# Softmax weights transposed by VectorE and DMA block swaps instead of TensorE, in a self-attention kernel

## The edit

The two TensorE transposes of p and the four copies behind them go. ScalarE computes the exponential of the upper batch twice: once with the lower one into `probs`, and, a step later, straight into the upper diagonal block of a new buffer `p_diag`; GpSimd copies the lower batch's into the lower diagonal block. VectorE's transpose works within 32 x 32 blocks, so four DMAs for each pair of quads put the off-diagonal 32 x 32 blocks of each batch in swapped places, and one VectorE transpose of 128 x 512 then gives `diag_t`. p is no longer normalised: v gets a column of ones (129 columns in `attend`), which gives the row sums in PSUM, and VectorE takes their reciprocal and applies it while adding r, in four instructions, one for each tile, instead of one. `attend` goes from three steps behind to seven and stands between the projection and the product, `ev` has eight places instead of four, p four places of two quads each, and `p_diag` is cleared by GpSimd ahead of the loop.

```diff
--- before.py
+++ after.py
@@ -36,7 +36,8 @@
     W3 = 3 * P
     S = 32
     Q = P // S
-    XT_RING, EV_RING = 4, 4
+    XT_RING, EV_RING, PAIRS = 4, 8, 4
+    W = 2 * P + 1
 
     ROUND_A = 2
     ROUND_Z = (QUADS - 2) // U
@@ -65,14 +66,13 @@
         xt_lo = sb("xt_lo", [P, XT_RING, T * P], fp32r)
         mv_hi = sb("mv_hi", [P, 2, T, W3], fp32r)
         mv_lo = sb("mv_lo", [P, 2, T, W3], fp32r)
-        ev = sb("ev", [P, EV_RING, T, 2 * P])
+        ev = sb("ev", [P, EV_RING, T, W])
         scores = sb("scores", [P, 2, T, M])
         shifted = sb("shifted", [P, 2, T, M])
-        probs = sb("probs", [P, 2, T, M])
+        probs = sb("probs", [P, PAIRS, C, T, M])
+        p_diag = sb("p_diag", [P, PAIRS, C, T, 2, M])
         row_max = sb("row_max", [P, 2, T, 1])
-        row_sum = sb("row_sum", [P, 2, T, 1])
         row_inv = sb("row_inv", [P, 2, T, 1])
-        p_norm = sb("p_norm", [P, 2, T, M])
         diag_t = sb("diag_t", [P, 2, T, P])
         y_pre = sb("y_pre", [P, 2, T, D])
         y_out = sb("y_out", [P, SLOTS, C * T, D])
@@ -80,8 +80,7 @@
         w_ps = ps("w_ps", [P, 512])
         t_ps = ps("t_ps", [P, 512])
         prod = ps("prod", [P, T, 512])
-        pt_ps = ps("pt_ps", [P, 512])
-        att_ps = ps("att_ps", [P, 512])
+        att_ps = ps("att_ps", [P, T, 256])
 
...
@@ -160,17 +158,32 @@
                 sp.wait_ge(xt_ready, j + C)
                 load(c + SLOTS, s)
 
+            def swap(r):
+
+                s = r // C % PAIRS
+                for b in range(2):
+                    for a in range(2):
+                        to, of = b * M + a * S, b * M + (1 - a) * S
+                        sp.dma_start(p_diag[to:to + S, s, :, :, b, (1 - a) * S:(2 - a) * S]
+                                     .rearrange("p c t j -> p (c t) j"),
+                                     probs[of:of + S, s, :, :, a * S:(a + 1) * S].rearrange("p c t j -> p (c t) j"))\
+                          .then_inc(swapped[s], 16)
+
             def step(i, k, r):
                 if r % C == 0:
-                    j, kj, rj = at(i, k, r, -6)
+                    if exists(i) and exists(i + U):
+                        reload(k * SLOTS + r // C, i, r // C)
+                    j, kj, rj = at(i, k, r, -10)
                     if exists(j):
                         store(kj * SLOTS + rj // C, j, rj // C)
-                    if exists(i) and exists(i + U):
-                        reload(k * SLOTS + r // C, i, r // C)
+                elif exists(i - 3):
+                    sp.wait_ge(expanded, i - 1)
+                    sp.wait_ge(upper_ready, i - 1)
+                    swap((r - 3) % U)
 
...
@@ -213,45 +226,32 @@
                     last = pe.matmul(o, xl, mv_hi[:, r % 2, t], start=False, stop=True)
                 last.then_inc(prod_ready, 1)
 
-            def transpose_p(j, r):
-                pe.wait_ge(p_ready, j + 1)
-                if past(j, 1):
-                    pe.wait_ge(pt0_copied, j * 2)
-                    pe.wait_ge(pt1_copied, j * 2)
-                for h in range(2):
-                    last = pe.transpose(pt_ps[:, h * P:(h + 1) * P],
-                                        p_norm[:, r % 2, 2 * h:2 * h + 2].rearrange("p a b -> p (a b)"), ident[:])
-                last.then_inc(pt_ready, 1)
-
             def attend(j, r):
-                pe.wait_ge(pt0_copied, j * 2 + 2)
-                pe.wait_ge(pt1_copied, j * 2 + 2)
+                pe.wait_ge(pt_ready, j + 1)
                 if past(j, 1):
                     pe.wait_ge(y_added, j)
                 for t in range(T):
-                    last = pe.matmul(att_ps[:, t * D:(t + 1) * D], diag_t[:, r % 2, t],
-                                     ev[:, r % EV_RING, t, P:2 * P], start=True, stop=True)
+                    last = pe.matmul(att_ps[:, t, 0:D + 1], diag_t[:, r % 2, t],
+                                     ev[:, r % EV_RING, t, P:W], start=True, stop=True)
                 last.then_inc(att_ready, 1)
 
             def step(i, k, r):
-                if exists(i - 3):
-                    transpose_p(i - 3, (r - 3) % U)
                 if exists(i + 1):
                     project_t(i + 1, (r + 1) % U)
+                if exists(i - 7):
+                    attend(i - 7, (r - 7) % U)
                 if exists(i):
                     product(i, r, 0)
                     product(i, r, 1)
-                if exists(i - 3):
-                    attend(i - 3, (r - 3) % U)
-
-            run(pe, step, -1, QUADS + 3)
+
+            run(pe, step, -1, QUADS + 7)
 
         @block.scalar
         def _(act):
             for n, w in enumerate((Wr, Wv)):
                 act.dma_start(w_in[:, 2 + n, :], w).then_inc(rv_loaded, 16)
             act.wait_ge(zeros_ready, 2)
-            act.activation(probs[:, 0, 0, 0:1], diag_t[:, 0, 0, 0:1], ACT.Exp)
+            act.activation(probs[:, 0, 0, 0, 0:1], p_diag[:, 0, 0, 0, 0, 0:1], ACT.Exp)
             act.wait_ge(w_t_ready, 1)
             act.copy(w_t[:].rearrange("p a b -> p (a b)"), w_ps[:, 0:2 * P]).then_inc(w_t_copied, 1)
             act.wait_ge(g_ready, 1)
...
@@ -281,19 +281,16 @@
 
             def exponentials(j, r):
                 act.wait_ge(shift_ready, j + 1)
-                if past(j, 2):
-                    act.wait_ge(p_ready, j - 1)
-                act.activation(probs[:, r % 2], shifted[:, r % 2], ACT.Exp).then_inc(exp_ready, 1)
-
-            def copy_pt(j, r):
-                act.wait_ge(pt_ready, j + 1)
-                if past(j, 2):
-                    act.wait_ge(att_ready, j - 1)
-                for b in range(2):
-                    rows = slice(b * M, (b + 1) * M)
-                    act.copy(diag_t[rows, r % 2, 0:T:2, rows],
-                             pt_ps[0:M, 0:2 * P].rearrange("p (h c) -> p h c", h=2)[:, :, rows])\
-                       .then_inc(pt0_copied, 1)
+                if past(j, 2 * PAIRS):
+                    act.wait_ge(pt_ready, j - 2 * PAIRS + 1)
+                act.activation(probs[:, r // C % PAIRS, r % C], shifted[:, r % 2], ACT.Exp).then_inc(exp_ready, 1)
+
+            def upper_exponentials(j, r):
+                act.wait_ge(shift_ready, j + 1)
+                if past(j, 2 * PAIRS):
+                    act.wait_ge(pt_ready, j - 2 * PAIRS + 1)
+                act.activation(p_diag[M:, r // C % PAIRS, r % C, :, 1], shifted[M:, r % 2], ACT.Exp)\
+                   .then_inc(upper_ready, 1)
 
...
             def step(i, k, r):
-                if exists(i - 3):
-                    copy_pt(i - 3, (r - 3) % U)
+                if exists(i - 1):
+                    copy_scores(i - 1, (r - 1) % U)
+                if exists(i - 2):
+                    upper_exponentials(i - 2, (r - 2) % U)
                 if exists(i + 1):
                     round_t(i + 1, (r + 1) % U)
-                if exists(i - 4):
-                    rectify(*at(i, k, r, -4))
+                if exists(i - 1):
+                    copy_prod(i - 1, (r - 1) % U, 1)
+                if exists(i - 8):
+                    rectify(*at(i, k, r, -8))
                 if exists(i):
                     copy_prod(i, r, 0)
-                    copy_scores(i, r)
-                    copy_prod(i, r, 1)
                 if exists(i - 1):
                     exponentials(i - 1, (r - 1) % U)
 
-            run(act, step, -1, QUADS + 4)
+            run(act, step, -1, QUADS + 8)
 
         @block.vector
         def _(dve):
@@ -348,57 +347,55 @@
                 dve.wait_ge(scores_copied, j * 2 + 2)
                 dve.tensor_reduce(row_max[:, r % 2], scores[:, r % 2], AX.X, ALU.max).then_inc(max_ready, 1)
 
-            def sums(j, r):
-                dve.wait_ge(exp_ready, j + 1)
-                dve.tensor_reduce(row_sum[:, r % 2], probs[:, r % 2], AX.X, ALU.add).then_inc(sum_ready, 1)
+            def transpose_p(j, k, r):
+                dve.wait_ge(swapped[r // C % PAIRS], (k * (U // C // PAIRS) + r // (PAIRS * C) + 1) * 64)
+                if past(j, 2):
+                    dve.wait_ge(att_ready, j - 1)
+                dve.transpose(diag_t[:, r % 2].rearrange("p t m -> p (t m)"),
+                              p_diag[:, r // C % PAIRS, r % C].rearrange("p t b m -> p (t b m)")).then_inc(pt_ready, 1)
 
             def inverses(j, r):
-                dve.wait_ge(sum_ready, j + 1)
-                if past(j, 2):
-                    dve.wait_ge(p_ready, j - 1)
-                dve.reciprocal(row_inv[:, r % 2], row_sum[:, r % 2]).then_inc(inv_ready, 1)
-
-            def copy_pt(j, r):
-                dve.wait_ge(pt_ready, j + 1)
-                if past(j, 2):
-                    dve.wait_ge(att_ready, j - 1)
-                for b in range(2):
-                    rows = slice(b * M, (b + 1) * M)
-                    dve.tensor_copy(diag_t[rows, r % 2, 1:T:2, rows],
-                                    pt_ps[M:2 * M, 0:2 * P].rearrange("p (h c) -> p h c", h=2)[:, :, rows])\
-                       .then_inc(pt1_copied, 1)
```

(108 more changed lines are left out.)

## The computation

```python
q = jnp.einsum('bmd,de->bme', x, Wq)
k = jnp.einsum('bmd,de->bme', x, Wk)
v = jnp.einsum('bmd,de->bme', x, Wv)
r = jnp.einsum('bmd,de->bme', x, Wr)
scores = jnp.einsum('bme,bne->bmn', q, k)
alphas = jax.nn.softmax(scores, axis=2)
new_e = jnp.einsum('bmn,bne->bme', alphas, v)
return jax.nn.relu(r + new_e)
```

## The kernel as it stood

| | before |
|---|---|
| median of 3 runs | 1031.37 us (1030.96 to 1031.81) |
| profiled execution | 1030.67 us |
| its span | 1028.9 us |
| PE busy | 1009.3 us (98%) |
| ACT busy | 950.7 us (92%) |
| DVE busy | 895.2 us (87%) |
| POOL busy | 778.9 us (76%) |
| packets of the sync engine's DMA queue | 665,888, taking 66.1% of 16 engines' span |
| granted TensorE clock | 0.999 |

### Its profile

How to read it: one execution, slowest core, us unless ns; L and a number is a source line. 1 busy time by engine, 2 the same in 40 slices (tenths; PEclk the granted TensorE clock), 3 DMA queues, 4 the chain that set the end, 5 groups by cost and what they waited for, 6 DMA issues and landing times.

```text
span 1028.9 us, 27153 instructions
## 1 busy us (share of the span) xinstructions
PE 1009.3 (98%) x6404; PEld 971.5 (94%) x6404; DVE 895.2 (87%) x2053; ACT 950.7 (92%) x2308; POOL 778.9 (76%) x1031
## 2 busy tenths in 40 slices
PE   5999999999999999999999999999999999999996
PEld 4999999999999999999999999999999999999995
DVE  4888888888888888888888888888888888888886
ACT  3899999999999999999999999999999999999996
POOL 4777777777777777777777777777777777777773
PEclk9999999999999999999999999999999999999999
DMA  8567766766766676677667667766766776676642
GB/s 133 104 125 148 138 124 136 142 130 128 143 135 124 139 140 129 127 142 138 122 140 138 129 125 146 136 123 140 137 130 128 143 136 122 138 141 128 130 96 82
DMA packets 666193, 134.72 MB, mean 131 GB/s; under 512 B 534592, under 2 KB 666176, under 8 KB 666176
## 3 DMA queue, kind: packets, MB, share of 16 engines
q1 hardware_dynamic: 665888, 134.39, 66.1%
q10 hardware_dynamic: 288, 0.13, 0.0%
HBM read 67.37 MB, written 67.11 MB: 131 GB/s over the span
## 4 chain that ended last, share of the span: by engine, by line
PE 92%; issue 2%; DVE 2%; POOL 2%; ACT 2%; DMA 0%; POOLq 0%; SPq 0%; ACTq 0%; DVEq 0%
PE att_ps L232 21%; PE prod L213 17%; PE prod L211 16%; PE prod L212 16%; PE t_ps L194 6%; PE t_ps L195 5%; PE t_ps L196 5%; PE pt_ps L222 5%; POOL shifted L419 1%; DVE xt L345 1%; ACT mv_hi L264 1%; ACT diag_t L294 1%; DVE row_max L349 0%; POOL xt_lo L412 0%; DVE mv_lo L337 0%
## 5 line engine op out<-in xcount | busy, mean ns | idle before, releaser
L412 POOL TENSOR_TENSOR xt_lo<-xt,xt_hi 128x512 fp32r<-128x512 f32 x256 | 331.3, 1294 | 20.5
L213 PE MATMUL prod<-mv_hi,xt_lo 128*128 128x384 f32 x1024 | 346.8, 339 | 0.0
L211 PE MATMUL prod<-mv_hi,xt_hi 128*128 128x384 f32 x1024 | 345.6, 337 | 0.5 <-ACT scores L280 0.5
L212 PE MATMUL prod<-mv_lo,xt_hi 128*128 128x384 f32 x1024 | 344.4, 336 | 0.0
L419 POOL TENSOR_TENSOR shifted<-scores,row_max 128x256 f32<-128x256 f32 x256 | 157.0, 613 | 205.2 <-DVE row_max L349 205.0
L271 ACT COPY ev<-prod 128x512 f32<-128x512 f32 x512 | 298.3, 583 | 7.9 <-PE prod L213 1.7
L232 PE MATMUL att_ps<-ev,diag_t 128*128 128x128 f32 x2048 | 269.5, 274 | 3.3 <-DVE diag_t L367 2.3
L232 PEld LDWEIGHTS att_ps<-ev,diag_t 128*128 128x128 f32 x2048 | 264.6, 191 | 4.0 <-ACT diag_t L294 4.0
L375 DVE TENSOR_TENSOR y_pre<-att_ps,ev 128x512 f32<-128x512 f32 x256 | 176.8, 691 | 50.5 <-PE att_ps L232 43.3
L337 DVE TENSOR_TENSOR mv_lo<-t_ps,mv_hi 128x512 fp32r<-128x512 f32 x256 | 177.1, 692 | 37.2 <-ACT mv_hi L264 26.8
L211 PEld LDWEIGHTS prod<-mv_hi,xt_hi 128*128 128x128 f32 x1024 | 192.8, 188 | 12.9 <-issue 1.5
(11 more groups left out here) (29 smaller groups left out, 893.7 us busy)
## 6 DMA issues: line engine op xcount, KB each, us to landing
x_in<-in_r_x_dram SPq DMA_DIRECT2D x512, 128.0 KB, 3.3
out_dram<-y_out SPq DMA_DIRECT2D x128, 512.0 KB, 3.4
w_in<-in_L_rec_Wr_dram ACTq DMA_DIRECT2D x1, 64.0 KB, 2.1
w_in<-in_L_rec_Wq_dram SPq DMA_DIRECT2D x1, 64.0 KB, 2.3
w_in<-in_L_rec_Wv_dram ACTq DMA_DIRECT2D x1, 64.0 KB, 2.2
w_in<-in_L_rec_Wk_dram SPq DMA_DIRECT2D x1, 64.0 KB, 2.3
```

What stands on the lines that cost most here:

```text
L211: pe.matmul(o, xh, mv_hi[:, r % 2, t], start=True, stop=False)
L212: pe.matmul(o, xh, mv_lo[:, r % 2, t], start=False, stop=False)
L213: last = pe.matmul(o, xl, mv_hi[:, r % 2, t], start=False, stop=True)
L412: pool.tensor_tensor(xt_lo[:, r % XT_RING], xt[:, r % 2], xt_hi[:, r % XT_RING], ALU.subtract).then_inc(xt_lo_ready, 1)
```

## Forecast, written ahead of the run

TensorE and VectorE were taken as co-bound after the change: 256 x 3.8 us = 973 us, plus 27 us outside the steps and about 10 us, gave 1010 us of span, some 1012 us of time; forecast 1014 us, 988 to 1050.

## Timing with the edit

The kernel now needs 3.5% less time.

| | before | after |
|---|---|---|
| median | 1031.40 us (1030.96 to 1031.81, 4 runs) | 995.66 us (994.66 to 995.79, 4 runs) |
| ratio after / before | | 0.9651, 95% interval 0.9635 to 0.9668 |
| span of the profiled execution | 1028.9 us | 993.7 us |

A forecast was written before the change was run, and what follows sets the result against it.

The forecast's parts named there:

- 27 us outside the steps: Span before the change lying outside its 256 steps, given as 1029 less 256 x 3.92, and added to the sum.
- 10 us more for the ends: Start and drain: about 10 us for four more drain steps, one DMA trip and the larger clearing of p_diag.
- VectorE as a second bound of 3.75 to 3.9 us: Loop step: VectorE goes to about 3.67 us busy, 3.75 to 3.9 us with gaps at waits, co-bound with TensorE.
- +170 ns a step: VectorE's balance per quad: minus two 294 ns copies and a 420 ns sum, plus 701 ns transpose and 477 ns.
- TensorE bounds the loop before, and a step without the transposes takes 3.7 us: Loop step: dropping the transposes of p saves about 0.20 us a quad from 3.92 us; TensorE alone allows about 3.7.
- ScalarE near 3.7 us: Loop step: ScalarE swaps two copies for one exponential and stays near 3.7 us a quad.
- The swaps stay hidden: DMA queue: 131,072 more packets raise its 66% share to some 80 to 85%; with two steps' room, swaps mostly stay hidden.
- TensorE is busy for 98%: Kernel before: TensorE busy for 98% of the span, with nearly the whole chain of waits on it, so it bounds.

## Afterwards

### Why the prediction was wrong

It forecast 1014 us, 17 us less; the kernel took 995.66 us, 35.7 us less. The direction was right. The sum was 256 steps of 3.80 us, 27 us outside the steps, and 10 us more for the ends. Measured were 3.71 us, 29 us and 16 us: the steps took 24 us less than forecast, and what lies outside them 7 us more, so part of the miss was made up by another one. Two slips in the sum are small: 1029 less 256 x 3.92 is 25 us and not 27, and the sum ends at 1012 us where the forecast says 1014.

**The step that failed: VectorE as a second bound of 3.75 to 3.9 us.** The prediction took 895 us busy, added the mean durations of the new instructions, took off those of the old, and got +170 ns a step, 3.67 us busy. VectorE is busy for 3.42 us a step, 0.06 less than the 3.48 before, and stands idle for about 0.27 us of each step while it waits for ScalarE's rounding of t. With the four small instructions replaced by one addition, which leaves the normalisation out, VectorE had 0.37 us less work in each step, the step stayed at 3.71 us, and the time fell by 3.1 us, in the drain. So the 25 us that the prediction held back for VectorE (256 x 0.1) were not there. The arithmetic failed because a mean duration is not the time that an instruction holds its engine. Here is a part of a step of the old kernel's timeline, first ScalarE's rounding of t, then VectorE's instructions one behind the other:

```profile
501.02 0.59 ACT L264 CAST mv_hi<-t_ps 128x512 fp32r<-128x512 f32 x1
500.38 0.62 DVE L367 COPY diag_t<-pt_ps 64x128 f32<-64x128 f32 x2
501.03 0.42 DVE L353 TENSOR_REDUCE row_sum<-probs 128x4 f32<-128x256 f32 x1
501.48 0.18 DVE L359 RECIPROCAL row_inv<-row_sum 128x4 f32<-128x4 f32 x1
501.69 0.69 DVE L337 TENSOR_TENSOR mv_lo<-t_ps,mv_hi 128x512 fp32r<-128x512 f32 x1
```

The two copies that went, 294 ns each, held VectorE for 0.65 us, the sum for 0.45 us, and the one addition, from its start at 499.65 us, for 0.73 us. In the changed kernel the four small instructions last 344 ns each, more than the 292 ns assumed, and yet hold it for 1.05 us together (501.31 to 502.36), since each starts before the one ahead of it has ended; the added transpose lasts 670 ns and holds it for 0.59 us. So the balance is 1.05 - 0.73 + 0.59 - 0.65 - 0.45 = -0.19 us a step, where durations gave +0.17. (The busy time, which leaves out the short gaps between instructions, fell by 0.06 us.) Balances for a full engine are to be made from one start to the next.

**TensorE bounds the loop before, and a step without the transposes takes 3.7 us: right in size, and wrong as a consequence of the transposes alone.** The main cause of the outcome, 0.20 us less in each of 256 steps, is that TensorE, which set the step, lost its two transposes while a new order of instructions cut a ring of waits that lay right under it. With nothing but the transposes taken out of the old kernel it took 1028.8 us against 1031.4 us, a gain of 2.6 us where 0.2 us a step promise over 50. Right under TensorE's 3.91 us lay a ring of waits of 3.88 us a step: ScalarE's rounding of t, VectorE's rest of t, transpose of x and maximum, GpSimd's subtraction of the maximum, ScalarE's exponential and copies of p, and the next rounding. The old profile had signs of it. Its page shows GpSimd standing 205.0 us in front of the subtraction until VectorE's maximum, and ScalarE 12.9 us in front of the exponential until that subtraction:

```profile
L419 POOL TENSOR_TENSOR shifted<-scores,row_max 128x256 f32<-128x256 f32 x256 | 157.0, 613 | 205.2 <-DVE row_max L349 205.0
...
L286 ACT ACTIVATE probs<-shifted 128x256 f32<-128x256 f32 x256 | 107.3, 419 | 24.1 <-POOL shifted L419 12.9
```

And its rest of t starts 0.67 us behind the rounding (501.02 to 501.69 in the rows above), where 0.62 us were enough in the kernel without the transposes: this hand-over had 0.05 us of slack. The other six hand-overs of this step took what they take there, within 0.01 us. With the maximum also moved ahead of the rest of t, and no work added or taken, the old kernel without its transposes took 991.1 us. So the gain of the change comes from two parts that only count together: TensorE freed of the transposes (two of them put back as idle work cost the changed kernel 48.8 us in a single run, and its step was 3.89 us again in spite of the new order), and a new order on VectorE and ScalarE in which the maximum stands ahead of the rest of t. The prediction listed the new order in no step of its sum; it got the sign right because the change, as far as its trace tells, cut the ring too, and that was luck. That the new order cuts it in the changed kernel itself is read from the order and from its trace, in which ScalarE no longer waits in front of its full exponential (0.1 us idle in all, against 31.8 us of such waits in the old kernel without transposes); putting the old order into the changed kernel was not tried.

**ScalarE near 3.7 us: understated in its effect.** It is busy for 3.61 us a step, less than the 3.71 before, but its instructions follow each other almost without idle time in the changed kernel: 67% of the chain that ended last lies on it and 23% on issue. With its second exponential cut from 413 to 227 ns a step fell to 3.66 us and the time by 12.1 us to 983.5 us. So the step of 3.71 us is ScalarE's, 0.05 us above TensorE's. The shares of the chain alone would not show it: with one addition for the four small instructions, at the same step of 3.71 us, 96% of the chain lay on TensorE.

**The ends: right in kind, too small.** The estimate was 10 us, measured are 15.7. The start is 2.3 us longer. Clearing the larger buffer on GpSimd takes 3.5 us where the smaller one took 0.95, filling the column of ones 0.7 us, and TensorE's first work waits for GpSimd's identity until 5.88 us instead of for a DMA until 3.53 us. The drain is 13.4 us longer. Behind the last product and its attend come six more attends; each waits for VectorE to empty PSUM and VectorE waits for each, so the two take turns, at 3.58 us a quad for the last of them. TensorE was busy for 3.74 of the four microseconds before 966 us and for 2.25 of the next four, both at a granted clock of 1.00; the clock was 0.65 in the four after them and 0.50 from there on, that is 1.2 instead of 2.4 GHz, and an attend took 2.06 us instead of 1.05. A quad took 2.66 us before the clock fell (968.89 to 971.55) and 3.58 us after it, so the lower clock has 4 to 5 us of the 13.4 us, an estimate from five attends. With the attend and all behind the swaps moved one step earlier, so that one quad fewer is left for the drain, it was 3.6 us shorter, and the kernel 2.3 us faster.

**The swaps stay hidden: right.** The queue's share rose from 66.1% to 75.2%, under the 80 to 85% forecast; a swap lands 1.9 us after its issue, and VectorE's transpose of p waited for none of them.

**What the profile offered.** "TensorE is busy for 98%" was true before and says little: PE is busy for 200.00 of 200 us in the old kernel, in the old kernel without transposes, and in the changed one, though it set the step only in the first. The share of the weight loads differs, and tells how much room TensorE has: 96.7% and 96.5% where it sets the step (the old kernel, and the changed one with less work for ScalarE), 94.2% in the changed kernel, 92.4% in the old one without transposes and with the maximum early, and 89.6% in the old one without transposes, where the ring sets the step. The Trainium skill, "Perfetto Trace Analysis", section Identifying the Most-Contended Engine, says that matmul busy time is not a good measure of how close TensorE is to its roofline, and that MFU and the busy share of LDWEIGHTS are to be used instead. The traces here agree on matmul busy time and on weight loads, with these numbers. The same section names the engine with the highest occupancy as the one to work on first. In the old kernel without its transposes that is ScalarE, with 93.5%, and yet 37.7 us came from moving one instruction of VectorE, which had 86.9%; there the ring decided and not an engine.

### What to carry to other kernels

Before a bound is taken away, look for the next one among rings of waits as well as among engines: go once round the in-order queues that wait for each other, from one instruction to the same one a step later, and look for the slack at each hand-over, that is how much later the next instruction starts than the one ahead of it allows. The distances of the starts themselves always add up to the step; the step less the slack is what the ring needs. Where that is within some per cent of the step (here 3.88 of 3.91 us), the gain is next to nothing until an instruction in the ring changes its place. Where a change both takes work off the bound and reorders the queues, price the two separately. A deeper pipeline is paid in the drain, at the pace of the drain's own steps (3.58 us a quad here) and not at that of the loop.

### What the runs showed of the hardware that was not expected

Instructions of VectorE that need not wait overlap. Four of 344 ns took 1.13 us from the first start to the last end, and a 128 x 512 block transpose of 670 to 701 ns let the next one start after 0.59 to 0.63 us. An exponential on 64 partitions took 413 ns where the one on 128 partitions with the same 256 elements in each took 419 ns; cut to 32 elements a partition it still took 227 ns.
